# A graph layer on a dense adjacency: the prologue rebuilt, with normalisation and first weights moved under the first two tiles

### What is the reference?

```python
edge_index = jnp.stack([src, dst])        # 200000 edges sorted by dst, 6250 nodes, 256 columns
x = x + gnn(layernorm(x), edge_index, edge_weight, ...)
x = x + ffn(layernorm(x)[None], ...)[0]   # a shared expert and 8 routed ones
...
def gcn_conv(x, src, dst, ew, W, b):      # with self loops of weight 1
    deg = segment_sum(ew, dst, N)
    dis = where(deg > 0, rsqrt(maximum(deg, 1e-12)), 0)
    norm = dis[src] * ew * dis[dst]
    return segment_sum(norm[:, None] * (x @ W)[src], dst, N) + b
...
h = relu(gcn_conv(x, src, dst, ew, W1, b1))   # 256 -> 64
z = relu(gcn_conv(h, src, dst, ew, W2, b2))   # 64 -> 32
```

### What does the change do?

The loads of `x` move from ScalarE's queue at the start to SyncE's queue after the store of the edge records, into other buffers. All integer casts of the records go to VectorE; ScalarE keeps the weights. Windows are gathered without a break, the seven batches are worked off one after the other, and the statistics of `x` are divided among them on VectorE. The inverse root is no longer a GpSimd power but three Newton steps on VectorE. Normalisation, turning and first weights move to the dense stage, two blocks at a time (25 pairs, the last of one block), between the eight groups that build the first two tiles. Multiplication then runs two tiles behind building instead of one. The uncovered row of edges is fetched in the fourth tile, its product with `dis` is taken on that row alone, and GpSimd clears its buffer instead of VectorE.

```diff
-        def pow_neg_half(out_, in_):
-            return nc.gpsimd.tensor_tensor(out_, in_, half[:, :], ALU.pow)
+        def root(v, link, y, x, t):
+
+            link(v.tensor_scalar(y.bitcast(i32), x.bitcast(i32), 1, None, ALU.logical_shift_right))
+            link(v.tensor_scalar(y.bitcast(i32), y.bitcast(i32), -1.0, float(0x5f3759df), ALU.mult, ALU.add))
+            for k in range(3):
+                link(v.scalar_tensor_tensor(out=t, in0=y, scalar=-0.5, in1=x, op0=ALU.mult, op1=ALU.mult))
+                link(v.tensor_tensor(t, t, y, ALU.mult))
+                link(v.scalar_tensor_tensor(out=y, in0=t, scalar=1.5, in1=y, op0=ALU.add, op1=ALU.mult))
...
+                sp.wait_ge(s_rf, 1)
+                sp.wait_ge(s_ra, 1)
+                rec4 = rec_dram.rearrange("(b p k) -> p b k", p=P, k=P * 3)
+                sp.dma_start(rec4[:, 0:RB, :], R[:, 0:RB, :, :].rearrange("p b j k -> p b (j k)")).then_inc(s_rs, 16)
+                sp.dma_start(rec4[:, RB, :], R[:, RB, :, :].rearrange("p j k -> p (j k)")).then_inc(s_rs, 16)
+                sp.wait_ge(s_rs, 32)
+                for k, (a, b) in enumerate(xpart[:-1]):
+                    sp.dma_start(xa[:, a:b, :], x[a * P:b * P, :].rearrange("(b p) d -> p b d", p=P)).then_inc(s_x[k], 16)
+                sp.wait_ge(s_xpad, 1)
+                sp.dma_start(xb[:, 0:NB - 1 - XA, :], x[XA * P:(NB - 1) * P, :].rearrange("(b p) d -> p b d", p=P)).then_inc(s_x[4], 16)
+                sp.dma_start(xb[0:LASTB, NB - 1 - XA, :], x[(NB - 1) * P:N, :]).then_inc(s_x[4], 16)
...
-                sp.wait_ge(s_rf, 1)
-                sp.wait_ge(s_ra, 1)
-                rec4 = rec_dram.rearrange("(b p k) -> p b k", p=P, k=P * 3)
-                sp.dma_start(rec4[:, 0:RB, :], R[:, 0:RB, :, :].rearrange("p b j k -> p b (j k)")).then_inc(s_rs, 16)
-                sp.dma_start(rec4[:, RB, :], R[:, RB, :, :].rearrange("p j k -> p (j k)")).then_inc(s_rs, 16)
-                sp.wait_ge(s_rs, 32)
...
                 for b, c0, n in batches:
-                    if b == 3:
-                        pool.wait_ge(s_var, 1)
-                        pow_neg_half(rstd[:, :], tmp[:, :]).then_inc(s_r, 1)
...
+                def moments_of(k):
+                    a, b = moments[k]
+                    for j, (p, q) in enumerate(xpart):
+                        if p < b and a < q:
+                            v.wait_ge(s_x[j], 16 if j < 4 else 32)
+                    for t in range(a, b):
+                        last = v.bn_stats(stat[:, t, :], x_of(t))
+                    link(last)
+                    for t in range(a, b):
+                        last = v.bn_aggr(mv[:, t, :], stat[:, t, :])
+                    return last
...
-                    if b >= 2:
-                        v.wait_ge(s_cov, b - 1)
-                        v.wait_ge(s_tr, 6 * (b - 1))
-                    v.tensor_tensor(dd[s][:, 0:n, :], G[:, c0:c0 + n, :, 1], twoc[:, c0:c0 + n].unsqueeze(2).broadcast_to([P, n, P]),
-                                    ALU.subtract).then_inc(s_dd, 1)
-                    v.wait_ge(s_dd, b + 1)
-                    for q in range(2):
-                        last = v.scalar_tensor_tensor(out=wp[s][:, q, 0:n, :], in0=dd[s][:, 0:n, :], scalar=float(q), in1=G[:, c0:c0 + n, :, 2],
-                                                      op0=ALU.is_equal, op1=ALU.mult)
+                    for c in range(c0, c0 + n):
+                        for q in range(2):
+                            last = v.scalar_tensor_tensor(out=wp[s][:, q, c - c0, :], in0=G[:, c, :, 1], scalar=twoc[:, q, c:c + 1], in1=G[:, c, :, 2],
+                                                          op0=ALU.is_equal, op1=ALU.mult, accum_out=cdeg[:, q, c:c + 1])
...
+                def rest(b, c0, n):
+                    s = b % 2
                     v.wait_ge(s_wp, b + 1)
-                    for q in range(2):
-                        last = v.tensor_reduce(cdeg[:, q, c0:c0 + n], wp[s][:, q, 0:n, :], AX.X, ALU.add)
-                    if b == NBATCH - 1:
...
+                    v.wait_ge(s_tr, 6 * b + 6)
+                    v.tensor_copy(wts[:, g0:g0 + w // GC, 3, :], bank[7][:, 0:w].rearrange("p (g r) -> p g r", r=GC)).then_inc(s_tv, 1)
+                for b, c0, n in batches:
+                    own(b, c0, n)
+                    last = moments_of(b)
+                    rest(b, c0, n)
+                    if b >= 1:
+                        copy_part(*batches[b - 1])
+                copy_part(*batches[-1])
+                link(v.tensor_scalar(tmp[:, :], mv[:, :, 1], EPS, None, ALU.add))
+                root(v, link, rstd[:, :], tmp[:, :], nmr[:, :])
...
+            pairs_of = [order[k:k + 2] for k in range(0, NB, 2)]
+            NPAIR = len(pairs_of)
...
+            AHEAD = 2
+            EARLY = AHEAD * GPT
+            first_of = [k * NPAIR // EARLY for k in range(EARLY + 1)]
+
+            def early_pairs(g):
+                return range(first_of[g], first_of[g + 1])
...
+                def copy_x(k):
+                    w = P * len(pairs_of[k])
+                    v.wait_ge(s_t, k + 1)
+                    if k >= 2:
+                        v.wait_ge(s_h, k - 1)
+                    v.tensor_copy(xt[:, k % 2, :, 0:w], bank[4 + k % 2].rearrange("p (k c) -> p k c", k=KD)[:, :, 0:w]).then_inc(s_xt, 1)
...
+                v.tensor_scalar(dis[:, :], degc[:, :], 0.0, None, ALU.is_gt)
+                link(v.tensor_scalar(clipped[:, :], degc[:, :], 1e-12, None, ALU.max))
+                root(v, link, tmp[:, :], clipped[:, :], guess[:, :])
+                v.tensor_tensor(dis[:, :], dis[:, :], tmp[:, :], ALU.mult).then_inc(s_g1, 1)
+                for gg in range(EARLY):
+                    if gg >= 1:
+                        build(gg)
+                    for k in early_pairs(gg):
+                        copy_x(k)
...
-                for t in range(1, NB):
+                    return v.tensor_tensor(o, dprod[:, :], o, ALU.add)
+                for t in range(AHEAD, NB):
                     for g in range(GPT):
-                        build(t * GPT + g, g % 2)
-                        if g == 0 and t >= 2:
-                            post(t - 2)
-                post(NB - 2)
-                post(NB - 1)
+                        build(t * GPT + g)
+                        if g == 0 and t == AHEAD + 1:
+                            v.wait_ge(s_dw, 16)
+                            v.wait_ge(s_clear, 1)
+                            m1.onehots(v, take_missed)
+                        if g == 0 and t > AHEAD:
+                            post(t - AHEAD - 1)
+                for t in range(NB - AHEAD - 1, NB):
+                    post(t)
 
...
             def _(pool):
-                pool.wait_ge(s_v, 3)
-                pow_neg_half(nmr[:, :], tmp[:, :]).then_inc(s_root, 1)
+                pool.wait_ge(s_n, ZONED)
+                pool.memset(missed1[:, :, :], 0.0).then_inc(s_clear, 1)
                 pool.wait_ge(s_st1, 16)
                 pool.wait_ge(s_trip, 1)
                 m1.gather(pool)
-                pool.wait_ge(s_dw, 16)
-                pool.wait_ge(s_taken, 1)
-                for h in range(2):
-                    part = missed1[h * H:(h + 1) * H, :, :]
-                    pool.tensor_tensor(part, part, disW[h * H:(h + 1) * H, :, h * P2:(h + 1) * P2], ALU.mult).then_inc(s_mscale, 1)
...
+                def normalise(k):
+                    if k >= 2:
+                        act.wait_ge(s_t, k - 1)
+                    for j, t in enumerate(pairs_of[k]):
+                        last = act.activation(xn[:, k % 2, j, :], x_of(t), ACT.Identity, bias=nmr[:, t:t + 1], scale=rstd[:, t:t + 1])
+                    last.then_inc(s_n, 1)
+
+                def keep(k):
+                    act.wait_ge(s_h, k + 1)
+                    if k == 0:
+                        act.wait_ge(s_g1, 1)
+                    for j, t in enumerate(pairs_of[k]):
+                        last = act.activation(g1[:, t, :], bank[6 + k % 2][:, j * H:(j + 1) * H], ACT.Copy, scale=dis[:, t:t + 1])
+                    last.then_inc(s_hcopy, 1)
...
-                for t in range(NB):
+                normalise(0)
+                normalise(1)
+                for gg in range(EARLY):
+                    evict(2 * gg)
+                    evict(2 * gg + 1)
+                    if gg == 0:
+                        act.wait_ge(s_dt, 1)
+                        act.activation(disT[:, :], bank[7][0:NB, P:2 * P], ACT.Copy).then_inc(s_dr, 1)
+                    for k in early_pairs(gg):
+                        if k + 2 < NPAIR:
+                            normalise(k + 2)
+                        keep(k)
...
+                def turn_x(k):
+                    pe.wait_ge(s_n, k + 1)
+                    if k >= 2:
+                        pe.wait_ge(s_xt, k - 1)
+                    for j in range(len(pairs_of[k])):
+                        for i in range(KD):
```

(179 more changed lines are left out.)

291 lines of the change are left out of this document (90 added, 201 removed).

### What did one profiled run look like?

The page is one execution under the profiler, slowest core; times in us unless marked ns, Lnnn a source line. Parts: engine busy times, 40 slices in busy tenths (PEclk is TensorE's granted clock), DMA queues, the critical chain, the costliest instruction groups (busy, mean ns, idle before and its releaser), DMA issues. The chain is left out here.

```text
span 2301.0 us, 59490 instructions
## 1 busy us (share of the span) xinstructions
PE 1972.5 (86%) x25363; PEld 1877.2 (82%) x25363; DVE 1390.3 (60%) x2666; ACT 1027.3 (45%) x1908; POOL 391.5 (17%) x325
## 2 busy tenths in 40 slices
PE   0555179999999999759999999996999999999994
PEld 0444079999999999648999999986999999999994
DVE  7533299999999999524444444444444444445442
ACT  2432045555555555314343434343555555555552
POOL 1400210000000000002121212122423232232221
PEclk9995589999999999879999999997999999999997
DMA  7200435555555555699988888831423342332224
GB/s 223 66 0 1 141 140 248 233 226 240 251 242 226 232 247 248 229 369 400 378 329 328 330 327 331 327 145 46 101 44 80 74 87 44 82 78 46 42 46 134
DMA packets 108539, 423.58 MB, mean 184 GB/s; under 512 B 23482, under 2 KB 80330, under 8 KB 89294
## 3 DMA queue, kind: packets, MB, share of 16 engines
q1 hardware_dynamic: 74465, 365.61, 41.1%
q0 software_dynamic: 26432, 47.57, 9.5%
q10 hardware_dynamic: 7436, 7.37, 1.0%
HBM read 222.52 MB, written 204.38 MB: 186 GB/s over the span
## 5 line engine op out<-in xcount | busy, mean ns | idle before, releaser
L753 ACT ACTIVATE adj<-psum,evict_scale 128x784 f32<-128x784 f32 x392 | 337.4, 911 | 371.2 <-PE psum L792 370.7
L792 PE MATMUL psum<-key_weight,eq_low 128*128 128x98 f16 x6272 | 341.5, 212 | 30.4 <-DVE key_weight L685 30.4
L792 PEld LDWEIGHTS psum<-key_weight,eq_low 128*128 128x128 f16 x6272 | 314.7, 98 | 59.6 <-issue 42.6
L685 DVE TENSOR_TENSOR key_weight<-eq_high,weights 128x3136 f16<-128x3136 f16 x196 | 356.0, 1816 | 0.0
L915 PE MATMUL psum<-w_parts,h_parts_routed 128*128 128x256 f32 x2544 | 322.4, 287 | 15.9 <-DVE h_parts_routed L933 15.9
L915 PEld LDWEIGHTS psum<-w_parts,h_parts_routed 128*128 128x128 f32 x2544 | 312.6, 194 | 17.3 <-DVE h_parts_routed L933 17.3
L904 PE MATMUL psum<-x_parts_routed,w_parts 128*128 128x256 f32 x2544 | 316.7, 284 | 2.8 <-DVE x_parts_routed L1560 2.8
L904 PEld LDWEIGHTS psum<-x_parts_routed,w_parts 128*128 128x128 f32 x2544 | 311.6, 193 | 3.4 <-DVE x_parts_routed L1560 3.4
L804 PE MATMUL psum<-adj,g 128*64 128x128 f32 x4802 | 312.0, 275 | 0.4 <-ACT adj L753 0.4
L804 PEld LDWEIGHTS psum<-adj,g 128*64 128x64 f32 x4802 | 276.9, 137 | 6.8 <-ACT adj L753 0.6
L933 DVE TENSOR_TENSOR h_parts_routed<-gelu_out_routed,h_parts_routed 128x512 fp32r<-128x512 f32 x212 | 146.3, 692 | 218.9 <-ACT h_parts_routed L927 218.8
(11 more groups left out here) (278 smaller groups left out, 1996.0 us busy)
## 6 DMA issues: line engine op xcount, KB each, us to landing
adjacency<-adj SPq DMA_DIRECT2D x49, 3136.0 KB, 10.7
adj<-adjacency SPq DMA_DIRECT2D x49, 1600.0 KB, 10.3
adj<-adjacency SPq DMA_DIRECT2D x49, 1536.0 KB, 7.2
xin<-expert_rows SPq DMA_DIRECT2D x54, 260.0 KB
x_first<-in_x_dram ACTq DMA_DIRECT2D x4, 1536.0 KB, 20.6
x<-in_x_dram SPq DMA_DIRECT2D x24, 256.0 KB, 10.7
result_sums<-x SPq DMA_DIRECT2D x24, 256.0 KB, 3.2
raw_up<-in_L_ffn_W1p_dram POOLq DMA_DIRECT2D x6, 1024.0 KB, 5.4
```

What stands on the lines that cost most here:

```text
L685: v.tensor_tensor(KW[b][:, :, :, :, :], eqhi[b][:, :, :, :].unsqueeze(1).broadcast_to([P, 4, g8, NB, 2]), w, ALU.mult).then_inc(s_key, 1)
L753: act.activation(o, sums_of.rearrange("p b (k h) -> p h b k", h=NB), ACT.Copy, scale=evs[:, :]).then_inc(s_ev, 1)
L792: last = pe.matmul(o, eqlo[b][:, q, :, r], KW[b][:, 2 * w:2 * w + 2, q, :, r], start=(w == 0), stop=(w == 1))
```

### How long did it take before?

| quantity | value |
|---|---|
| median time, 3 runs | 2304.59 us |
| the profiled execution: its time / its span | 2302.7 us / 2301.0 us |
| TensorE matmul busy | 1972.5 us (86%) |
| VectorE busy | 1390.3 us (60%) |
| ScalarE busy | 1027.3 us (45%) |
| TensorE in 40 to 80 us / 80 to 120 us | 9.85 us / 23.69 us busy |
| TensorE in 400 to 600 us | 200.00 us busy |
| granted TensorE clock in 80 to 120 / 200 to 240 us | 1.00 / 0.62 of full speed |

### What was predicted before the run?

Block-by-block waiting was to bound the prologue, with VectorE and TensorE both full only from the second tile. The terms −120 + 24 − 13.5 + 8.5 + 6 = −95 us gave 2210 us, range 2178 to 2245 us.

### What happened to the run time?

The edit saved 4.9% of the run time.

The changed kernel takes 2190.09 us (median of 4 runs, 2188.16 to 2193.42) against 2304.01 us before (median of 4, 2299.53 to 2305.27). The ratio is 0.9506, 95% interval 0.9491 to 0.9521: 113.9 us less. The profiled execution took 2191.47 us, with a span of 2189.7 us.

The account below looks back on a forecast made before the run.

Parts of the forecast that it names:

- the first stage: Prologue up to the dense stage: gathers from 30 us, first batch near 38, dense stage near 100, 120 us earlier.
- the building of keys: Dense stage: eight groups of key building at 3.3 us each, partly hidden, counted within the 103 us.
- The dense stage up to the third tile: Dense stage with 25 pairs in eight groups: 103 us instead of 79, for two tiles instead of one, +24 us.
- some 70 us as pipelined pairs: Pairs in the dense stage: projection (46.3 us) and turning (32.9 us) bound them on TensorE, some 70 us.
- The uncovered row: Its fetch, now inside the full loop, was to add about 8.5 us.
- The second multiplication at the end: End of the dense stage: a second multiplication with no building over it, +6 us.
- The tile saved: Dense stage builds two tiles instead of one before the full loop, which saves 13.5 us.
- The strongest way to slower: Pairs hand over serially between four engines, x loads hold back gathers: some 115 us added, 2325 us; slower 0.03.

### Why was the prediction right, and where its sum was off?

The prediction was 2210 us, 95 us less; measured were 2190.1 us, 113.9 us less. It was right that the first stage waits block by block and not for a full engine, and that this stage would lose some 120 us. It put the time that the blocks take in their new place too high, because it took TensorE's busy time for their limit, and it did not say which link of the chain had to give way.

**What made the kernel faster: the chain from block to block.** In the kernel before, ScalarE's queue held the normalisation of the next block behind the eviction of the last one. TensorE's queue held that next block's turning ahead of the product of the block before it, so each block waited for the full round. The timeline of the kernel before (L361 eviction, L351 normalisation, L563 turning, L555 product; the lines from 240.40 us on are of its dense stage and are used further down):

```profile
186.55 0.22 ACT L361 ACTIVATE g<-psum 128x64 f32<-128x64 f32 x1 [1.53 <-PE psum L555]
...
186.67 0.59 ACT L351 ACTIVATE xn<-x_first,nmr,rstd 128x256 f32<-128x256 f32 x1
...
187.31 0.69 PE L563 MATMUL psum<-ident,xn 128*128 128x128 f32 x2 [0.80 <-ACT xn L351]
...
187.79 0.96 PE L555 MATMUL psum<-gw_sb,xt 128*128 128x64 f32 x4
...
188.79 0.22 ACT L361 ACTIVATE g<-psum 128x64 f32<-128x64 f32 x1 [1.53 <-PE psum L555]
...
240.40 8.22 POOL L174 TENSOR_TENSOR nmr<-tmp,half 128x49 f32<-128x49 f32 x1 [150.35 <-DVE dis L710]
...
273.10 0.16 DVE L619 SCALAR_TENSOR_TENSOR edge_src_c<-edge_rows_c 128x1 uint32<-128x1 f16 x1 [20.77 <-DMA edge_rows_c<-edge_records]
...
282.82 7.80 DVE L682 TENSOR_TENSOR eq_low<-iota,src_low 128x2048 f16<-128x2048 f16 x1
290.55 8.37 DVE L685 TENSOR_TENSOR key_weight<-eq_high,weights 128x3136 f16<-128x3136 f16 x1
...
299.32 1.21 DVE L682 TENSOR_TENSOR eq_low<-iota,src_low 128x2048 f16<-128x2048 f16 x1
```

Eviction, normalisation, turning and product followed one another, 2.24 us a block (186.55 to 188.79 us; all but a few blocks are that far apart, so some 110 us for 49), and every engine idled for part of it. With this way of working put back into the changed kernel (single blocks, one buffer for the turned block, ScalarE one block ahead, all blocks in one go) it took 2258.2 us, 68.1 us more. Taking back ScalarE's second pair of lead alone cost 49.1 us, the pairs alone 20.2 us, the second buffer alone 15.2 us. (They don't add up; each lengthens the same chain.) In the traces of these four the third tile of the dense stage began 67.4, 49.0, 19.9 and 14.6 us later than in the changed kernel, so the loss lies in the stretch with the blocks. So the largest part of the 113.9 us is the pipeline of the blocks, and the largest single part of that is the order of two lines on ScalarE's queue: normalising two pairs ahead.

**Not the overlap with the building of keys.** With all pairs ahead of the remaining seven groups, so that nothing runs under the building, the kernel took 2184.7 us, 5.4 us less than the changed one (the intervals of the ratios, 0.9473 to 0.9508 and 0.9491 to 0.9521, overlap). Unbroken, ScalarE sets the pace with 1.54 us a pair, seven groups follow at 3.31 us, and the third tile begins 8.1 us sooner. With the pairs between the groups, TensorE waits 10.5 us for keys and VectorE 28.1 us for turned blocks in 112 to 176 us. The prediction held the building of keys to be partly hidden; hiding it was no gain.

**The rest.** The load order: with 42 of 49 blocks of x loaded first again the kernel took 2200.6 us, 10.5 us more. The remaining 35 to 39 us (113.9 less 70 to 74 us for the blocks, which is the old way of working through them against unbroken pairs by ratios and by medians, less 10.5, plus 5.4 for the overlap) is read from the traces and no run put it back. Before, the dense stage up to the loop's pace took 62.7 us beyond its first tile (its last key ended at 949.30 us; 48 tiles of 13.61 us before that is 296.0 us, 76.3 us after the stage's start, less the tile's 13.6 us). In it are 8.22 us of GpSimd root, 3.43 us of scaling, 20.77 us of VectorE waiting for the uncovered row's record, 7.67 us for its message, and a group of keys that took 16.5 us beside GpSimd's 14.87 us product instead of 3.31 us (above, L682 takes 7.80 us beside it and 1.21 us after; L685 takes 8.37 us beside it and 1.78 us at 300.45 us). The changed stage keeps some 8 us of degrees and root and 11.3 us for the uncovered row, and it ends with 5.6 us more of multiplication; that leaves some 38 us. The Trainium skill, "SBUF — State Buffer", section "A bandwidth-pool intuition that's wrong (but worth ruling out)", says that GpSimd and a two-port operation of VectorE cannot run at the same time and that one blocks the other fully. These lines agree: beside 14.87 us of GpSimd the two VectorE instructions took 13.2 us longer.

**The prediction's terms, one by one.**

- The first stage was to be 120 us shorter, with gathers at 30 us, the first batch near 38 us and the dense stage near 100 us. Measured: 32.20, 42.37 and 96.07 us, 123.6 us shorter. Right; the batch came later because x loads beside the gathers (10.2 us from the first gather, 7.4 us without x), and VectorE's 48 us from there to its last batch was less than the 52 us taken.
- The dense stage up to the third tile was to take 103 us and took 80.7 us (96.07 to 176.73 us). This is the term that was mis-sized. It came from "some 70 us as pipelined pairs", taken from TensorE's busy sums before, 46.3 us for the product and 32.9 us for the turning. Those sums are mostly of TensorE at its lower level: two turnings 0.69 us and a block's product 0.96 us in 180 to 200 us, where the granted clock reads 0.50. With the pairs in one go a pair's turning took 0.66 us and its product 1.00 us, half as much a block, 41 us for all 49. In the changed kernel the two took 25.4 and 16.5 us for some 22 pairs in 112 to 176 us, which makes an estimated 47 us for all, 23 us under the 70 us.
- The uncovered row was to cost 8.5 us and cost 11.3 us of VectorE, with some 1.5 us more of slow groups around it (12.8 us beyond the loop's pace from 176.73 us to the last key).
- The second multiplication at the end was to cost 6 us: the stretch from the last key to the next stage grew by 5.6 us. The tile saved, 13.5 us, was 13.6 us.
- The sum by these terms is -114 us at the end of the dense stage against the -95 us predicted; the pairs made it 22 us and the first stage 4 us less, the uncovered row 4 us more, and the stage before had been 76.3 us up to the loop's pace, not 79 us, 3 us more. 2190.1 us lies within the stated 2178 to 2245 us.
- The strongest way to slower, pairs that hand over serially, was put at 115 us together with late gathers. It was worth naming: with ScalarE one pair ahead it happens, at 4.30 us a pair, and costs 49 us. It did not come because the change looks two pairs ahead.

### What carries over to other kernels?

When a loop crosses several engines, write down for each in-order queue what stands ahead of the next item's first step: here one pair more of lead on ScalarE was worth 49 us, more than twice what pairing brought, and it took no further buffer. Overlapping such a chain with other work is not the same as shortening it; once the chain is short, putting it under something else can bring nothing, as here. And a busy sum that was measured in a waiting loop at a low clock overstates what the same work takes in a full one.

### What did the runs show of the hardware that was not expected?

TensorE's granted clock joined in the chain. With ScalarE one pair ahead, a pair's steps ran one behind the other, TensorE idle between them (1.58 us ahead of a turning), and the clock read 0.55 of full speed in 112 to 176 us. With the old way through the blocks it read 0.50 in 112 to 210 us (the lower level, 1.2 GHz), and with pairs in one go 0.97 in 112 to 176 us. So waiting was paid twice: the product of a pair took 1.81 us at the lower level and 1.00 us at the upper. The Trainium skill, "TensorE: Matmul & The Clock Gate", section "What's actually happening", says that the gate is set by how busy the array has been recently and that the throttled state is the default; these stretches agree.

The clock's column is no good guide ahead of its first change. For the kernel before it reads 1.00 in 80 to 160 us, yet two turnings took 0.69 us at 110.41 us just as at 187.31 us, where it reads 0.50, and 0.44 us at 170.25 us (the upper level). The durations of like instructions tell the level there.
